# TensorE's step: the last piece of the projection ahead of the second head's product with the values

### Which function is being tuned?

```python
qkv = xn @ Wqkv_w.T + Wqkv_b           # 16 query, 8 key heads of 128; values as 4 of 256
p1 = softmax(causal(q[..., 0] @ k[..., 0].T * scale))
p2 = softmax(causal(q[..., 1] @ k[..., 1].T * scale))
o = (p1 - lam * p2) @ v                # 8 heads, 256 wide
o = o * rsqrt(mean(o * o) + EPS) * subln_w * (1.0 - LAMBDA_INIT)
s = o.reshape(B, S, H * D) @ out_w.T + out_b
```

### Which lines change?

In TensorE's step, `proj(b, g, x, 3)` moves ahead of `weigh_values(b, g, 1)`. The order of all other engines is as it was.

```diff
@@ -872,8 +872,8 @@
                 proj(b, g, x, 1)
                 weigh_values(b, g, 0)
                 proj(b, g, x, 2)
+                proj(b, g, x, 3)
                 weigh_values(b, g, 1)
-                proj(b, g, x, 3)
                 project_out(b, g, 0)
                 project_out(b, g, 1)
                 if isinstance(n, int) and n == 2:
```

### What did one profiled run look like?

How to read it: one execution, slowest core, us unless ns; L and a number is a source line. 1 busy time by engine, 2 the same in 40 slices (tenths; PEclk the granted TensorE clock), 3 DMA queues, 4 the chain that set the end, 5 groups by cost and what they waited for, 6 DMA issues and landing times.

```text
span 761.3 us, 17689 instructions
## 1 busy us (share of the span) xinstructions
PE 638.1 (84%) x5397; PEld 498.8 (66%) x5398; DVE 506.5 (67%) x1186; ACT 457.7 (60%) x1347; POOL 192.6 (25%) x170
## 2 busy tenths in 40 slices
PE   0758878979889999989999998468999999999940
PEld 0546757868778888879898887343566666666630
DVE  4478966978869888869889899436544444444425
ACT  2578777558769889878989898426332323232302
POOL 1011112117883111112121211140232323222330
PEclk9988989899999999999999999778999999999995
DMA  9615465646796573753845754965987868787647
GB/s 312 214 22 118 122 123 110 118 105 143 165 224 132 99 174 73 145 131 78 168 105 92 182 105 112 262 157 113 169 142 116 168 111 164 114 157 121 112 63 227
DMA packets 245488, 105.89 MB, mean 139 GB/s; under 512 B 222529, under 2 KB 236097, under 8 KB 245409
## 3 DMA queue, kind: packets, MB, share of 16 engines
q1 hardware_dynamic: 234704, 83.87, 52.8%
q0 software_dynamic: 7488, 10.27, 7.7%
q10 hardware_dynamic: 3216, 10.77, 4.0%
HBM read 33.62 MB, written 16.69 MB: 66 GB/s over the span
## 4 chain that ended last, share of the span: by engine, by line
PE 40%; issue 18%; DMA 12%; DVE 11%; ACT 9%; POOL 7%; SPq 3%; ACTq 0%; DVEq 0%; POOLq 0%
PE PS L739 13%; PE PS L740 13%; PE PS L741 13%; DMA WK<-WK 7%; POOL xrow_dram L643 3%; POOL rm L690 2%; POOL WK L669 2%; DVE WK L1300 2%; SPq L425 2%; DMA y_dram<-WK 1%; DVE mx L1429 1%; ACT WK L1076 1%; DVE WK L1447 1%; ACT WK L1090 1%; DMA XTB<-GU 1%
## 5 line engine op out<-in xcount | busy, mean ns | idle before, releaser
L739 PE MATMUL PS<-WK 128*128 128x128 f16 (+1 forms) x448 | 119.4, 266 | 40.4 <-DMA WK<-WK 22.9
L739 PE MATMUL PS<-W,WK 128*128 128x256 f16 (+1 forms) x451 | 124.2, 275 | 15.6 <-DMA WK<-WK 15.6
L739 PE MATMUL PS<-XTB,W 128*128 128x256 f16 x384 | 106.6, 278 | 23.8 <-DMA XTB<-GU 20.9
L740 PE MATMUL PS<-W,WK 128*128 128x256 f16 (+1 forms) x451 | 124.0, 275 | 0.0
L741 PE MATMUL PS<-W,WK 128*128 128x256 f16 (+1 forms) x451 | 123.9, 275 | 0.0
L740 PE MATMUL PS<-WK 128*128 128x128 f16 (+1 forms) x448 | 119.6, 267 | 0.0
L741 PE MATMUL PS<-WK 128*128 128x128 f16 (+1 forms) x448 | 119.5, 267 | 0.0
L1023 ACT ACTIVATE WK<-PS,qkb 128x256 f16<-128x256 f32 x192 | 81.1, 486 | 50.9 <-PE PS L741 50.2
L740 PE MATMUL PS<-XTB,W 128*128 128x256 f16 x384 | 106.4, 277 | 0.0
L741 PE MATMUL PS<-XTB,W 128*128 128x256 f16 x384 | 106.2, 277 | 0.0
L729 POOL DMA_INDIRECT y_dram<-WK x39 | 61.0, 1563 | 174.1 <-DVE WK L1622 85.2
(11 more groups left out here) (188 smaller groups left out, 1488.8 us busy)
## 6 DMA issues: line engine op xcount, KB each, us to landing
stage<-in_wgu SPq DMA_DIRECT2D x16, 704.0 KB, 5.1
WK<-WK SPq DMA_TRANSPOSE x206, 3.1
GU<-in_wqkv ACTq DMA_DIRECT2D x3, 1024.0 KB, 12.4
stage<-in_wd ACTq DMA_DIRECT2D x4, 768.0 KB, 4.8
W<-in_wd ACTq DMA_DIRECT2D x4, 768.0 KB, 7.2
y_dram<-fb_s SPq DMA_DIRECT2D x17, 128.0 KB, 4.3
s_dram<-WK SPq DMA_DIRECT2D x8, 256.0 KB, 3.3
WK<-s_dram SPq DMA_DIRECT2D x4, 512.0 KB, 5.0
```

The costliest lines, as they stand in the source:

```text
L739: nc.tensor.matmul(o, ah, bh, start=first, stop=False, **kw)
L740: nc.tensor.matmul(o, al_, bh, start=False, stop=False, **kw)
```

### What were the times without the change?

| | before |
|---|---|
| median of 3 runs | 767.45 us (764.81 to 769.61) |
| profiled execution: own time | 763.09 us |
| profiled execution: span | 761.3 us |
| mean granted TensorE clock | 0.949 |
| TensorE matmul busy | 638.1 us, 84% |
| VectorE busy | 506.5 us, 67% |
| ScalarE busy | 457.7 us, 60% |
| attention, TensorE busy, 210 to 330 us | 112.60 of 120 us |
| attention, TensorE busy, 330 to 470 us | 135.11 of 140 us |

### What did the forecast say?

TensorE was taken to nearly fill the 32 attention steps of about 12.8 us, so only waits could move: 0 to +0.1 us a step, 0 to +3 us in all, giving 769 us, between 763 and 777.

### What happened to the run time?

The kernel now needs 0.76% more time.

| | before | after |
|---|---|---|
| median of 16 runs each | 766.75 us (763.56 to 769.61) | 771.97 us (767.79 to 776.9) |
| ratio, 95% interval | | 1.0076 (1.0054 to 1.0097) |
| profiled execution: own time | 763.09 us | 771.03 us |
| profiled execution: span | 761.3 us | 769.3 us |
| mean granted TensorE clock | 0.949 | 0.947 |

The kernel became slower by 0.76%: 5.8 us (0.0076 times 766.75), with an interval of 4.1 to 7.4 us. Ratios and their intervals are taken from the fast runs alone, and they need not equal the quotient of two medians.

The account below looks back on a forecast made before the run.

Parts of the forecast that it names:

- most likely within 1%: Whole kernel: chance 0.75 of a time within 1%, 0.07 faster and 0.18 slower by over 1%.
- No work is added or removed, so only waits can move.: TensorE's attention steps: twelve matmuls (1.3 us together) change places with nine (1.0 us), so only waits can move.
- The moved piece waits for its bank, which VectorE still reads: Before the projection's last piece on TensorE: about 0.1 us wait in one kind of step, nothing in the other.
- ScalarE's squares of the product and VectorE's mean square slip by up to 0.7 us in that step.: Behind the values' product, 1.3 to 1.4 us later: squares, mean square and next low halves slip up to 0.7 us.
- The output's transpose, on which TensorE waits, closes the step and absorbs both delays: Before the second head's output projection: TensorE waited 0.46 us for this transpose, which should absorb both small delays.
- The later product has no price of its own.: Implied in the attention steps: the values' product comes 1.3 to 1.4 us later, its small delay absorbed at the step's close.
- most of the loss in the early steps: Of 0 to +3 us in all, most falls in early steps, where VectorE and ScalarE carry extra work.
- The strongest way to the other side: Where the second head's transpose comes late, the moved piece fills that wait, up to 6.6 us; time near 761 us.

### Why was the prediction nearly right, and what it left out?

The prediction said 769 us, 763 to 777, and most likely within 1%. Measured were 771.97 us and +0.76%. The direction of its sum was right, its size was not: it forecast 0 to +3 us, and the loss was 5.8 us (4.1 to 7.4).

*"No work is added or removed, so only waits can move."* Right for the work: 17689 instructions in both traces. Not right for the waits: the same matmuls also ran slower. In step 7, an early step, 24 projection matmuls took 4.18 us instead of 2.51, at the lower level of TensorE's clock.

*The moved piece waits for its bank, which VectorE still reads: about 0.1 us in one kind of step, nothing in the other.* Right in kind, too small in size. In the trace of after it is 0.26 us in seven of the 16 steps of the loop (steps 12 to 27), 0.14 to 0.24 us in four, 0.06 us in two and nothing in three. The forecast compared the end of VectorE's operation with the time at which TensorE would arrive, and left out what lies between that end and the first matmul: 0.15 us in step 18 of the kernel after (312.33 to 312.48). The trace of before had this number too, in the values' piece of a step, which began at 308.74 us behind an operation that ended at 307.73 + 0.87 = 308.60 us. Over steps 12 to 18 and 20 to 26 the gaps beyond the pitch sum to 2.6 us.

*ScalarE's squares of the product and VectorE's mean square slip by up to 0.7 us in that step.* Right within 0.1 us: in the step that was forecast, the mean square came 9.56 us behind the start of the last score matmul instead of 8.80, and in the next one 8.80 in both.

*The output's transpose, on which TensorE waits, closes the step and absorbs both delays, that of the piece and that of the product.* This was the step that failed. Only the steps in which TensorE waits for that transpose absorb it: there the wait fell from 0.46 to 0.21 us. Other steps have no such wait, and they pass the delay on: two of them took 12.39 or 12.40 us instead of 12.25 or 12.26 in each trace with the bank wait. With three of the product's matmuls put ahead of the last piece, which removes the bank wait alone, they took 12.25 us again.

*The later product has no price of its own.* This was implied, and it is wrong. The product ends 1.3 us later, behind the piece's twelve matmuls, and this shows at two places. The first is the turn of the loop, behind step 19: ScalarE's idle time there was 1.05 to 1.32 us with the old order in the step ahead of it and 2.75 to 3.33 us with the new one or its parts. Putting the old order back in the last step of the loop's body brought 1.05 us, and taking the new order in that step alone brought 3.33 us. VectorE waits for ScalarE there, and its first operation behind its own pause came 14.5 us after the maxima of step 19 (the row maxima of the scores, which mark the start of a step) with the old order and 16.0 to 16.8 us after them with the new one or its parts. The second place is the early steps. From step 3 to step 12, the four traces with the late product took 146.3 to 146.8 us and the four others 144.6 to 144.8 us. Step 7 holds 1.0 us of this: there projection matmuls ran at a pitch of 0.21 us instead of 0.11, the lower of the clock's two levels (1.2 instead of 2.4 GHz), behind a pause of 1.77 us instead of 1.49. Step 3 holds 0.9 us, in three of the four late traces. Part of this second share may only have moved: these three took 50.3 to 50.8 us for the three steps ahead of it, and three of the traces without the late product 51.2 to 51.5 us.

The sum by stretches, as means of the traces with the new order in a stretch against those with the old: steps 3 to 12 +1.9 us (146.6 against 144.7), the turn +1.7 us (18.6 against 16.9), the other 14 steps of the loop +2.5 us (180.0 against 177.6; 1.8 without one step of 14.68 us that no other trace has), steps 27 to 31 -0.6 us (51.6 against 52.2, sorted by the order in steps 28 to 30). Two further kernels had only a part of the change, three matmuls of the product or of the piece ahead. They count by the place of the product in the first term and as new at the turn, and are left out in the last two. Together these are 4.8 to 5.5 us, beside 5.8 us measured; each stretch was seen once per kernel. The forecast put most of the loss in the early steps, and 1.9 us of it fell there.

The main cause, by the traces, is that the head's product, on which ScalarE's queue waits, ends 1.3 us later, for a piece whose reader had slack (in step 18 before, ScalarE read the piece 0.76 us after the end of its last matmul, with no idle time in between): 3.6 us by these means, about half at the turn of the loop and half in the early steps. The wait before the piece's own bank is the smaller part, 1.2 to 1.9 us (the third and fourth terms). In the 14 steps of the third term the kernel with the late product but no bank wait took 176.7 us, as before (176.8), and the one with the bank wait but a product only 0.4 us late 178.7 us.

The times of whole kernels don't settle these shares. With the late product alone the ratio was 1.0020 (0.9997 to 1.0042), with the bank wait in full and the product only 0.4 us late 1.0030 (1.0001 to 1.0059). The second of these also had the long turn (2.79 us), so an end 0.4 us later is enough for the turn, and the two costs are not fully separate. Nor do the parts add up to the whole: the new order in the first 12 steps alone measured 1.0007 (0.9979 to 1.0035), from step 12 on 1.0038 (1.0014 to 1.0062), and everywhere but in steps 19 and 27 1.0014 (0.9988 to 1.0041). The last is below the interval of the whole change (1.0054 to 1.0097), and by the ratios themselves 4.8 us less, where the turn explains 1.7 us. Why is open.

Two more things stay open. Why the pause in step 7 was 0.28 us longer and the clock fell behind it in each trace with the late product was not tested alone. The Trainium skill, in "TensorE: Matmul & The Clock Gate", Part 1, says that the number of slow matmuls at the start of a kernel differs from run to run. The first three steps here agree: with the same code they took 50.8 us in one trace and 52.5 us in another, and the granted clock from 50 to 80 us was 0.94 and 0.87. Four traces on each side make such a chance unlikely in step 7 and don't rule it out. And the loop turns once in this kernel, so the price of a turn was seen once per run.

The strongest way to the other side, that the moved piece would fill the waits for the second head's transposes, did not come: TensorE waited 6.2 us for transposes from 205 to 470 us, as against 6.6 us. Those waits lie at the first head's product and at the output projection, not where the piece was put.

### What carries over to other kernels?

- Before an independent block is moved ahead of a block that another engine waits for, ask who waits for each. Here the piece's readers had slack and the product's reader was an engine with a queue in order.
- When two times of different engines lie within 0.2 us of each other, add the time from the end of one to the start of the other, taken from a wait of the same kind in the trace. A forecast wait of 0.11 us became 0.26 us through it.
- A wait near the end of a loop's body can cost at the turn even if it delays no operation. Compare the idle time behind the turn, not only the operations ahead of it.

### What did the runs show of the hardware?

- At the turn of the loop each engine stood idle for microseconds: TensorE 2.3 to 3.2 us, VectorE 2.4 to 2.7, ScalarE 1.05 to 3.33. ScalarE's idle time went with the moment at which the last wait ahead of the turn was satisfied. By the profile's modelled ends, the last matmul of the product ended 5.85 or 5.86 us behind the start of the maxima in the three traces with the short turn of ScalarE, and 6.26 to 7.49 us behind them in the five with the long one. ScalarE's first operation of the next round came 3.7 to 4.0 us after that matmul in the first three, 3.9 to 5.0 us in the others. That ScalarE's sequencer reaches its branch only when this wait is over fits these numbers and was not measured by itself.
- The Trainium skill, in "Runtime: NRT & Kernel Launch", Instruction fetch mechanics, says that a branch to code which is not in the two blocks at hand must fetch it before the engine goes on, and that such a block has 16 KiB. The instruction queue of the profile after (packets, MB, share) agrees with the size, 0.67 MB in 41 packets:

```profile
q8 instruction: 41, 0.67, 0.4%
```

 That a fetch makes up the pause at the turn is shown by no run here.
- TensorE started 0.14 to 0.15 us after the end of the VectorE operation on which it waited (for example 308.60 to 308.74 us before, 312.33 to 312.48 us after).
